# Layer 0 of a four-layer block: table lookups spread over the attention and the feed-forward half, and the loops of the feed-forward exchanged

## What was changed

The indices are cut into 66 pieces of 256 (before: 64 of 264), the down projection's 22 first, then four for each of the eleven hidden tiles of gate and up. The first 30 are looked up in the attention stage, two ahead of block 0's scaling and seven in each block; the other 36 in the feed-forward, one for each pair of hidden tile and token block. Gate and up weights live in a ring of three tiles. The feed-forward runs through the hidden tiles outside and the token blocks inside, and does the down projection at its end. `xn` of all blocks stays in SBUF; since hidden values of all tokens then need room, the last four hidden tiles are written over `x`, which is stored to HBM at the start of the stage and read back for the final sum. The layer norm of block b+1 is done inside block b, with its sums over chunks on GpSimd. The zeroing of `slots_x` in HBM (16 MB, for layer 2) moves from the feed-forward to the attention, after the ninth index load. Loops over blocks in layer 0 are unrolled.

```diff
+    def xn_of(self, b, p):
+        return self.into(b) if self.into else self.both[p % len(self.both)]
...
+    def pooled(self, b):
+        return self.pooled_from == 0 or b >= self.pooled_from
...
-        wf = ctx.enter_context(core.nc.sbuf_tensor("wf", [P, LOOKUPS * LOOKUP], F32))
...
+        xn = sb("xn_all0", [P, C, T])
+        w_down = sb("w_down0", [P, J0, D])
+        w_ring = sb("w_ring0", [P, RING, 2, C, P])
         with ExitStack() as inner:
-            layer0_attention(core, inner, wf)
+            look = Lookup(core, ctx, w_down, w_ring)
+            layer0_attention(core, inner, xn, look)
         with ExitStack() as inner:
-            layer0_ffn(core, inner, wf)
-def layer0_attention(core, ctx, wf):
+            layer0_ffn(core, inner, xn, look)
+RING = 3
+PIECE = 256
+PIECES_DOWN = 2 * J0
+PIECES = PIECES_DOWN + 4 * J0
+PIECES_FIRST = PIECES_DOWN + 4 * (RING - 1)
...
+class Lookup:
...
+        self.idx = sb("idx", [P, self.AHEAD, PIECE], I32)
+        self.bit0, self.bits = sb("bit0", [P, 2, PIECE], I32), sb("bits", [P, 2, 3, PIECE], I32)
+        self.cand = sb("cand", [P, 2, 8, PIECE])
...
+    def place(self, n):
+        if n < PIECES_DOWN:
+            return self.w_down[:, n // 2, n % 2 * PIECE:(n % 2 + 1) * PIECE]
+        j, part = (n - PIECES_DOWN) // 4, (n - PIECES_DOWN) % 4
+        return self.w_ring[:, j % RING, part // 2, 2 * (part % 2):2 * (part % 2) + 2, :].rearrange("p c n -> p (c n)")
+    def fetch(self, sp, n):
+        if n >= self.AHEAD:
+            sp.wait_ge(self.idx_used.sem, n - self.AHEAD + 1)
+        sp.dma_start(self.idx[:, n % self.AHEAD, :], self.core.io["L0_idx"][:, n, :])\
+          .then_inc(self.idx_in[n % self.AHEAD].sem, 16)
+    def candidates(self, act, n):
+        act.wait_ge(self.bit0_ready.sem, n + 1)
+        act.wait_ge(self.stepped.sem, 1)
+        if n >= 2:
+            act.wait_ge(self.kept.sem, n - 1)
+        for q in range(8):
+            m = act.activation(self.cand[:, n % 2, q, :], self.bit0[:, n % 2, :], ACT.Identity,
+                               bias=self.table[:, 2 * q:2 * q + 1], scale=self.step[:, q:q + 1])
+        m.then_inc(self.cand_ready.sem, 1)
+    def steps(self, dve):
+        dve.wait_ge(self.table_in.sem, 16)
+        pairs = self.table[:, :].rearrange("p (n two) -> p n two", two=2)
+        dve.tensor_tensor(self.step[:, :], pairs[:, :, 1], pairs[:, :, 0], ALU.subtract).then_inc(self.stepped.sem, 1)
+    def mask(self, dve, n):
+        p, src = n % 2, self.idx[:, n % self.AHEAD, :]
+        dve.wait_ge(self.idx_in[n % self.AHEAD].sem, 16 * (n // self.AHEAD + 1))
+        if n >= 2:
+            dve.wait_ge(self.picked.sem, 4 * (n - 1))
+        dve.tensor_scalar(self.bit0[:, p, :], src, 1, None, ALU.bitwise_and).then_inc(self.bit0_ready.sem, 1)
+        for q in range(3):
+            m = dve.tensor_scalar(self.bits[:, p, q, :], src, 2 << q, None, ALU.bitwise_and)
+        m.then_inc(self.idx_used.sem, 1)
+    def pick(self, dve, n):
+        if n + 1 < PIECES:
+            self.mask(dve, n + 1)
+        p = n % 2
+        dve.wait_ge(self.cand_ready.sem, n + 1)
+        dve.wait_ge(self.idx_used.sem, n + 1)
+        if n > 0:
+            dve.wait_ge(self.picked.sem, 4 * n)
+        dve.memset(self.hop[:, :], 0.0).then_inc(self.picked.sem, 1)
+        for q, n_out in enumerate((4, 2, 1)):
+            stride = 2 << q
+            dve.wait_ge(self.picked.sem, 4 * n + 1 + q)
+            dve.memset(self.hop[:, :], 0.0)
+            dve.copy_predicated(self.cand[:, p, 0::stride, :],
+                                self.bits[:, p, q, :].unsqueeze(1).to_broadcast([P, n_out, PIECE]),
+                                self.cand[:, p, stride // 2::stride, :]).then_inc(self.picked.sem, 1)
+    def keep(self, pool, n):
+        pool.wait_ge(self.picked.sem, 4 * n + 4)
+        pool.tensor_copy(self.place(n), self.cand[:, n % 2, 0, :]).then_inc(self.kept.sem, 1)
...
-    BLOCK = LOOKUPS // NB
-    FIRST = BLOCK - 3 * C - 1
-    START = [FIRST, FIRST + 4, FIRST + 7, FIRST + 10, BLOCK]
...
-    norm = Norm(core, ctx, 0)
+    norm = Norm(core, ctx, 0, into=lambda b: xn[:, :, b * TB:(b + 1) * TB], pooled_from=1)
...
+    SHARE = (2, 2, 1, 2)
+    BEFORE = PIECES_FIRST - NB * sum(SHARE)
+    assert BEFORE >= 0
+    def pieces(b, oc):
+        first = BEFORE + b * sum(SHARE) + sum(SHARE[:oc])
+        return range(first, first + SHARE[oc])
...
-            with sp.Fori(0, NB) as b:
-                sp.wait_ge(k.xn_ready.sem, b + 1)
-                sp.dma_start(io["xn_saved"].rearrange("(c p) t -> p c t", p=P)[:, :, bass.ds(b * TB, TB)],
-                             norm.xn[:, :, :]).then_inc(xn_out.sem, 16)
-                for i in range(BLOCK):
-                    sp.wait_ge(idx_used.sem, BLOCK * b + i + 1)
-                    fetch(BLOCK * b + (i + AHEAD), i % AHEAD)
-            for n in range(AHEAD):
-                sp.wait_ge(idx_in[n].sem, 16 * (LOOKUPS // AHEAD + 1))
-            sp.wait_ge(xn_out.sem, 16 * NB + 1)
+            for n in range(look.AHEAD, PIECES_FIRST + look.AHEAD):
+                look.fetch(sp, n)
+                if n == 2 * look.AHEAD:
+                    sp.wait_ge(zeroed.sem, 1)
+                    clear_slots(sp, core, zero, cleared)
+            sp.wait_ge(cleared.sem, 64)
         @block.tensor
         def _(pe):
-            def body(b, more):
-                norm.tensor_var(pe, b)
+            pe.wait_ge(k.loaded_first.sem, k.loaded_first.base)
+            norm.tensor_mean(pe, 0)
+            norm.tensor_var(pe, 0)
+            for b in range(NB):
                 grp.wait_block(pe, b)
                 norm.wait_ready(pe, b)
-                pe.wait_ge(k.loaded.sem, k.loaded.base)
+                if b == 0:
+                    pe.wait_ge(k.loaded.sem, k.loaded.base)
                 for g in range(4 * C):
+                    if b + 1 < NB and g == 4:
+                        norm.tensor_mean(pe, b + 1)
+                    if b + 1 < NB and g == 12:
+                        norm.tensor_var(pe, b + 1)
                     grp.wait_free(pe, b, g)
                     oc, which = g // 4, g % 4
                     project(pe, k.ps[:, grp.bank(g), :], lambda c: wa[:, which, c, oc * P:(oc + 1) * P],
-                            lambda c: norm.xn[:, c, :]).then_inc(k.filled.sem, 1)
-                if more:
-                    pe.wait_ge(x_in.sem, 16 * (NB - 1))
-                    norm.tensor_mean(pe, b + 1)
-            pe.wait_ge(k.loaded_first.sem, k.loaded_first.base)
-            norm.tensor_mean(pe, 0)
-            each_block(pe, body)
...
-            act.wait_ge(k.v_chain.sem, k.v_chain.base + 2)
-            with act.Fori(0, NB) as b:
-                act.wait_ge(xn_out.sem, 16 * b + 1)
-                norm.scalar(act, b, lambda: candidates(b, 0, FIRST))
+            act.wait_ge(k.v_chain.sem, k.v_chain.base + 1)
+            norm.scalar_square(act, 0)
+            for n in range(BEFORE):
+                look.candidates(act, n)
+            norm.scalar_root(act, 0)
+            for b in range(NB):
                 for oc in range(C):
-                    candidates(b, START[oc], START[oc + 1])
+                    for n in pieces(b, oc):
+                        look.candidates(act, n)
                     if oc >= 2:
                         grp.wait_emptied(act, b, 4 * (oc - 2) + 3)
                     else:
                     grp.wait_filled(act, b, 4 * oc + 2)
                     act.activation(g_sb[:, oc % 2, :], k.ps[:, grp.bank(4 * oc + 2), :], ACT.Sigmoid,
                                    bias=ba[:, 2, oc:oc + 1]).then_inc(k.emptied_a.sem, 1)
+                    if b + 1 < NB and oc == 1:
+                        norm.scalar_square(act, b + 1)
+                    if b + 1 < NB and oc == 2:
+                        norm.scalar_root(act, b + 1)
         @block.gpsimd
         def _(pool):
...
+            for n in range(BEFORE):
+                look.keep(pool, n)
+            for b in range(NB):
+                if b + 1 < NB:
+                    pool.wait_ge(x_in.sem, 16 * (NB - 1))
+                    norm.pool_x(pool, b + 1)
+                for oc in range(C):
+                    for n in pieces(b, oc):
+                        look.keep(pool, n)
+                    if b + 1 < NB and oc == 1:
+                        norm.pool_squares(pool, b + 1)
...
-            with dve.Fori(0, NB) as b:
-                norm.vector(dve, b, lambda: pick(b, 0, FIRST))
-                chain.start(dve, 2 + b * per_block)
+            dve.memset(zero[:, :], 0.0).then_inc(zeroed.sem, 1)
+            look.steps(dve)
+            look.mask(dve, 0)
+            norm.vector_centre(dve, 0)
+            for n in range(BEFORE):
+                look.pick(dve, n)
+            norm.vector_scale(dve, 0)
+            for b in range(NB):
+                chain.start(dve, 1 + b * per_block)
                 for oc in range(C):
-                    pick(b, START[oc], START[oc + 1])
```

(199 more changed lines are left out.)

100 lines of the change are left out of this document (31 added, 69 removed).

## The computation

```python
def _L0_attn_ref(x, Wq, bq, Wk, bk, Wv, bv, Wg, bg):
    ...
    g = jax.nn.sigmoid(jnp.einsum('bsd,ed->bse', x, Wg) + bg)
    kv_state = jnp.cumsum(k * v, axis=1)
    return q * kv_state * g

def _L0_ffn_ref(x, lut, gate_idx, up_idx, down_idx):
    ...
    def _ghost_linear(x, idx, lut):
        w = lut[idx]
        return jnp.einsum('bsh,oh->bso', x, w)
    gate = _ghost_linear(x, gate_idx, lut)
    up = _ghost_linear(x, up_idx, lut)
    h = jax.nn.silu(gate) * up
    return _ghost_linear(h, down_idx, lut)

xn = _layernorm(x, axis=-1)
x = x + _L0_attn_ref(xn, ...) + _L0_ffn_ref(xn, ...)
```

## Baseline

| what | value |
|---|---|
| median of 3 runs | 4521.35 us (4518.22 to 4521.99) |
| profiled execution | 4516.89 us, span 4515.1 us |
| TensorE busy | 3968.8 us, 88% of the span |
| VectorE busy | 2068.5 us, 46% |
| ScalarE busy | 1324.2 us, 29% |
| GpSimd busy | 278.4 us, 6% |
| first matmul of layer 0's feed-forward | at 418.12 us |

### One profiled run, no edit

One profiled execution on the slowest core, in us unless ns is written; L12 is line 12 of the kernel. 1 busy time (PEld: TensorE's weight loads), 2 busy tenths in 40 slices (PEclk: granted clock), 3 DMA queues, 4 the chain that ended last, 5 costly groups with the idle time before them and its releaser, 6 DMA issues. The chain is left out here.

```text
span 4515.1 us, 51534 instructions
## 1 busy us (share of the span) xinstructions
PE 3968.8 (88%) x19697; PEld 1674.3 (37%) x19880; DVE 2068.5 (46%) x3969; ACT 1324.2 (29%) x1885; POOL 278.4 (6%) x322
## 2 busy tenths in 40 slices
PE   6658999899997997899988639996889999999998
PEld 2223444344443221444457414442223333333333
DVE  7785000121222872322212245654666666676661
ACT  6775000011110352111112102221334444444442
POOL 0000000000000011211100240000000000000000
PEclk8888999899998896899999859996999999999999
DMA  3114100200001100200059752213210210001001
GB/s 108 29 29 156 50 9 0 86 14 14 14 14 24 34 18 33 85 20 15 12 189 353 256 168 77 75 65 82 50 43 20 53 30 23 23 16 30 21 4 38
DMA packets 131191, 268.59 MB, mean 59 GB/s; under 512 B 19540, under 2 KB 62420, under 8 KB 128560
## 3 DMA queue, kind: packets, MB, share of 16 engines
q1 hardware_dynamic: 107312, 216.70, 15.0%
q0 software_dynamic: 12288, 28.21, 2.1%
q10 hardware_dynamic: 11392, 20.98, 1.2%
HBM read 182.11 MB, written 89.06 MB: 60 GB/s over the span
## 5 line engine op out<-in xcount | busy, mean ns | idle before, releaser
L1023 DVE TENSOR_REDUCE part_max<-ps 128x1 f32<-128x512 f32 (+2 forms) x1600 | 897.4, 603 | 481.7 <-PE ps L916 412.9
L1004 ACT ACTIVATE expT<-ps 128x1024 f32<-128x1024 f32 (+3 forms) x800 | 672.9, 893 | 970.6 <-PE ps L951 821.8
L916 PE MATMUL ps<-kst,qst 128*128 128x512 bf16 (+7 forms) x1417 | 431.5, 360 | 44.0 <-DVE part_max L1023 38.3
L945 PE MATMUL ps<-qf,kf 32*128 32x512 f32 (+6 forms) x3200 | 424.4, 601 | 32.0 <-ACT expT L1004 11.6
L283 PE MATMUL ps<-xn,wa 128*128 128x512 f32 x768 | 345.0, 610 | 67.7 <-issue 58.4
L283 PE MATMUL ps<-xn,wf 128*128 128x512 f32 x832 | 359.9, 594 | 10.7 <-DVE wf L1363 10.7
L283 PE MATMUL ps<-xn_in,wf 128*128 128x512 f32 (+1 forms) x704 | 304.9, 595 | 24.0 <-DMA xn_in<-xn_saved 21.3
L965 PE MATMUL ps<-expT,ones 128*32 128x512 f32 (+3 forms) x2560 | 293.3, 530 | 0.0
L434 ACT ACTIVATE cand<-bit,table,step 128x264 f32<-128x264 int32 x512 | 259.2, 594 | 59.0 <-DVE bit L469 59.0
L916 PEld LDWEIGHTS ps<-kst,qst 128*128 128x128 bf16 (+1 forms) x1600 | 134.5, 99 | 303.8 <-DVE part_max L1023 233.8
L283 PEld LDWEIGHTS ps<-xn,wa 128*128 128x128 f32 x768 | 149.4, 196 | 262.8 <-issue 255.0
(11 more groups left out here) (248 smaller groups left out, 4259.6 us busy)
## 6 DMA issues: line engine op xcount, KB each, us to landing
w_exp<-in_L_we SPq DMA_DIRECT2D x64, 768.0 KB, 5.5
slots_x<-zero SPq DMA_DIRECT2D x4, 4096.0 KB, 28.4
xe<-slots_x SPq DMA_DIRECT2D x64, 256.0 KB, 7.4
slots_y<-ye ACTq DMA_DIRECT2D x64, 256.0 KB, 6.5
qst<-q_p SPq DMA_DIRECT2D x128, 128.0 KB, 3.1
q_p<-halves SPq DMA_DIRECT2D x36, 256.0 KB, 2.7
idx<-in_L_idx SPq DMA_DIRECT2D x68, 132.0 KB, 2.1
wf<-in_L_wq SPq DMA_DIRECT2D x3, 2816.0 KB, 17.0
```

The source lines that it names most:

```text
L916: pe.matmul(k.ps[:, bank, 0:width], qst[0:K_M, b % 2, g, i * P:(i + 1) * P], kst[0:K_M, keys, 0 if quads[u].shared else g, c * TB:c * TB + ...
L945: m = pe.matmul(k.ps[:, g, cols], kf[at:at + K_S, keys, j * P:(j + 1) * P], qf[at:at + K_S, slot, cols], start=not diagonal, stop=not whol ...
L1004: act.activation(expT[:, s % 2, heads, span(s)], k.ps[:, heads, span(s)], ACT.Exp, scale=scale).then_inc(exp_done.sem, 1)
L1023: dve.tensor_reduce(part_max[:, b % 2, TPB * g + i, c:c + 1], k.ps[:, bank, 0:width], X_AXIS, ALU.max).then_inc(max_emptied.sem, 1)
```

## Timing with the edit

New time over old: 0.9711, so faster.

The changed kernel takes 4391.52 us (median of 4 runs, 4383.54 to 4398.62) against 4521.62 us before: a ratio of 0.9711, with a 95% interval of 0.9696 to 0.9726. It is faster by 130.1 us. The forecast was 4385 us, with 4352 to 4418 us as its range.

A forecast was written before the change was run, and what follows sets the result against it. The prediction took TensorE to bound both layer 0 stages after the change: 282 us attention + 457 us feed-forward + 2 us = 741 us against 877 us, saving 136 us, so 4385 us, range 4352 to 4418 us.

The forecast's parts named there:

- the lookup set its pace: Layer 0's attention stage before: about 418 us, with VectorE busy 332 us, ScalarE 303 us and TensorE only 272 us.
- TensorE's 21 us at the stage's end: End of layer 0's attention before: TensorE idles 21 us until xn is back from HBM; the change removes this wait.
- TensorE would stop waiting for the norm: Layer 0's attention: TensorE idles 62 us ahead of the variance matmuls before; with 34 pieces fewer, TensorE bounds the stage.
- The size of the stage: Layer 0's attention after the change: 282 us, from projections, sums of the norm, lead, and waits with the drain.
- The one for waits and the drain: Layer 0's attention: some 12 us of waits and the drain of the last chunk, a short index wait included.
- The lead: Start of layer 0's attention: about 30 us until the first xn is there.
- the matmuls of the norm: Layer 0's attention: some 10 us of TensorE for the sums of the norm.
- a short wait for indices: Layer 0's attention: index loads wait briefly behind the 16 MB of zeros, counted within the 12 us of waits and drain.
- the 36 pieces hide: Layer 0's feed-forward: a step takes TensorE 6.9 us, ScalarE and VectorE 4.6 us each; the stage stays at 457 us.
- The four sums at the end: End of layer 0's feed-forward: four sums wait for the last group, adding 2 us.
- The way to the other side: Feed-forward: hand-overs across three engines stretch 36 steps from 6.9 to 11 us, kernel about 4533 us; chance of slower 0.03.
- The total: Layer 0's two stages end at 741 us instead of about 877 us, saving 136 us; kernel likeliest 4385 us.

## Afterwards

### Why the prediction was right

**What set the attention stage before.** The prediction said that the lookup set its pace and that, with 34 of its 64 pieces gone, TensorE would. In the main this is right. The feed-forward began at 418.1 us before and at 292.5 us after, and those 125.7 us are nearly all of the measured 130.1 us. With 34 repeated pieces of lookup added to the attention stage, the feed-forward left as it was and the zeros for layer 2 sent in four parts instead of one go (the paragraph on the zeros says why), the kernel took 4484.87 us against 4387.4 to 4391.5 us of the changed kernel. **The main cause of the gain is that these pieces left VectorE's and ScalarE's order of work in the attention: 93 to 97 us hang on it, of the 130.1 us.** Their own work was 34 x 3.9 = 133 us on VectorE; not all of it shows, since a part ran beside the projections. The projections themselves did not get faster: 229.8 us of matmuls before, 231.0 us after.

One reading behind this was wrong. The prediction put TensorE's 21 us at the stage's end down to `xn` coming back from HBM. VectorE's last sum of the stage ended 15.6 us after the last projection, and only 5.7 us of the 21.3 us were the change of stage and the load. With the 34 repeated pieces, and `xn` kept in SBUF, TensorE still stood 19.4 us there; without them it is 2.8 us.

**The norm.** The prediction took it as given that TensorE would stop waiting for the norm once the pieces were gone; it did not tell the two apart. This step was wrong: they are separate. With the norm put back between the blocks, and only the 30 pieces left in the stage, the kernel took 4459.98 us, 72.6 us more than the changed one beside it and outside the forecast range. Three pieces, centring, squares, root, reciprocal and scaling stand in a row there, and TensorE does no projection for 27 us at each border, against 7 us with the norm inside the block. So the sum held because the change moves the norm too, a reason that the prediction does not give.

The 72.6 us are an upper bound for the norm. That kernel's stage is 70 us longer, and 11.1 us of it come from five pieces ahead of the first projection instead of two; of the rest, a part belongs to the three pieces inside the norm, which no run took out.

The two changes do not add up: 93 to 97 us for the pieces and some 60 us for the norm are together more than the whole of 130 us. Either one alone leaves TensorE waiting for other engines at the borders. Everything but the moved pieces brought 4521.4 - 4484.9 = 37 us, everything but the moved norm 4522.7 - 4460.0 = 63 us (each against the kernel before on the same chip), and the whole change 130 us, 30 us more than these two together. Of these 30 us, 18 us are the later first projections of the two kernels (11.1 and 6.7 us); some 12 to 15 us are left that come only with both. The pieces are worth more than the norm either way, with the rest of the change in place: 63 us against 37 us where one comes alone, 93 to 97 us against 73 us at most where it comes last. No run takes back alone the other parts of the change in this stage: `xn` kept in SBUF, and the norm's sums over chunks on GpSimd, with which the norm's matmuls fell from 40.5 to 18.5 us. They are in the 37 us as well as in the 63 us.

**The size of the stage.** The forecast was 282 us, and the stage took 292.5 us. Two terms were too small. The one for waits and the drain was 12 us and came out at 21.9 us: waits of 7.0, 7.0 and 5.1 us at the three borders and 2.8 us at the end. The lead was 30 us, and the first projection started at 35.4 us. The projections were 231.0 us, as forecast, and the matmuls of the norm some 6 us in blocks 1 to 3, where 10 us were counted. The 19.1 us at the borders come from a wait for all of the block before: TensorE stands until VectorE has read the last bank, although the banks that it writes first have long been free. With a wait for each group's own bank the stage took 267.6 us and the kernel 4369.16 us, 18.2 us less than the changed kernel beside it; the projections alone were 7.8 us shorter, at a granted clock of 0.99 instead of 0.95.

**The zeros ahead of the indices.** The prediction counted a short wait for indices behind the 16 MB of zeros. In the changed kernel it is 0.2 us: four pieces are loaded ahead and a block uses only seven in 65 us. A longer one was near: with the 34 repeated pieces, 15 in a block, and the zeros in one go VectorE stood 19.3 us for one index load, and sending the zeros in four parts took that away and 19.1 us of the stage with it. The Trainium skill, "DMA: Bandwidth & Descriptors", section "Queues, rings and completion order", says that each DMA engine takes the descriptors of a ring in order. By that rule, a load behind the zeros waits for them, and the traces agree: an index load took up to 20.4 us to land there, with a median of 2.1 us.

**The feed-forward.** The prediction said that the 36 pieces hide behind 6.9 us of TensorE a step, and that the stage stays at 457 us. Right: a step lasts 6.86 us, ScalarE idles 2.35 us and VectorE 2.70 us in it, and the stage's matmuls run from 292.5 to 747.4 us without a gap, 455 us against 458.7 us before. The exchange of the loops costs TensorE nothing. It is what lets a lookup be used soon after it is made: gate and up weights of one tile serve all four blocks, so a ring of three tiles suffices. The four sums at the end cost 2.5 us after the last matmul, against 0.8 us for one sum before, near the 2 us forecast.

**The way to the other side** that the prediction named, hand-overs between three engines that stretch a feed-forward step to 11 us, did not occur.

**The total.** Layer 0 ends at 750.0 us in the profile where 741 us were forecast, and at 877.7 us before, where 877 us were read. What is above the forecast is the stage's 10 us; the feed-forward gave 2 us back. Layer 0 gained 127.7 us by the profiles and the kernel 130.1 us; measured once more, the kernel gained 4522.7 - 4387.4 = 135.3 us. So the kernel's time lies 2 to 7 us from its forecast and the stage 10 us from its own; what lies between is the 2 us of the feed-forward and spread between runs.

### What to carry to other kernels

Work that must be done somewhere can go beside a stage in which TensorE is busy for the whole time, as long as its share of a step, hand-overs included, stays below TensorE's: here 36 pieces of lookup left the feed-forward at 455 us. Exchange loops if that makes the product usable in small pieces there. A chain across engines that stands between two blocks can be nearly as dear as an overfull engine (here some 60 us beside 93 to 97 us), and taking out one of the two shows only part of what both give, so look at the idle time of the bound engine at the borders and not at sums of busy time. A wait for a whole block at a border, where a wait for the bank to be written would do, is worth a look once the other causes are gone: here 18 us.

### What the runs showed of the hardware

**A scan takes longer beside GpSimd's adds.** The cumulative sum on VectorE (128x512) took 1.28 us in all sixteen cases before, but 3.18 us in two of sixteen after. Both lie at the border of two blocks, where GpSimd now adds up the chunks of `x`. The timeline of the changed kernel:

```profile
96.94 2.34 POOL L189 TENSOR_TENSOR xs<-x 128x1024 f32<-128x1024 f32 x1
97.19 3.17 DVE L593 TENSOR_TENSOR_SCAN kvs<-ones,carry,kv 128x512 f32<-128x512 f32 x1
99.36 2.06 POOL L191 TENSOR_TENSOR xs<-xs 128x512 f32<-128x512 f32 x1
```

GpSimd's own add of 512 elements takes 2.06 us here, and in the kernel before, in later layers, 1.26 us in the median. With the norm put back between the blocks GpSimd's adds fell beside the scaling of `xn` instead: no scan took longer than 1.29 us, but that scaling took 3.00 us beside an add, where it took 2.29 us without one. The 1.9 us lie in front of VectorE's last read of the bank, for which TensorE waits, so by estimate 1.9 of the 7.0 us at these two borders are this; at the third border, where GpSimd adds nothing, the wait is 5.1 us, 1.9 us less. Whether the scan ran slower or was held up the times do not decide: it ended 1.1 us after GpSimd's first add did (100.36 and 99.28 us), and alone it takes 1.28 us. The Trainium skill, "GPSIMD Engine Reference", section "Specifications", says that GpSimd shares its SBUF interfaces with VectorE and that VectorE instructions with two SBUF inputs contend with it. The scan reads two tensors from SBUF, the scaling two as well, and the 3.17 us against 1.28 us and 3.00 us against 2.29 us agree with that.

**The granted clock fell in waits of 5 to 7 us and not in one of 1.4 us.** Stretches around one border of the changed kernel, where TensorE stood 7.0 us up to 101.28 us (the stretch, its length, busy us and instructions of TensorE, its weight loads, VectorE, ScalarE and GpSimd, then the granted clock, the DMA share and GB/s):

```profile
90.00:94.30 4.30, 4.28 (x10) 1.54 (x9) 4.01 (x13) 4.28 (x10) 0.40 (x1) 1.00 0.11 30
...
98.00:101.30 3.30, 0.01 (x1) 0.02 (x1) 3.23 (x4) 1.96 (x4) 3.22 (x2) 0.50 0.00 0
101.30:104.00 2.70, 2.70 (x3) 1.16 (x4) 2.57 (x9) 0.94 (x2) 0.12 (x1) 0.50 0.00 0
104.00:107.00 3.00, 3.00 (x8) 1.47 (x7) 2.81 (x7) 3.00 (x7) 0.40 (x1) 0.95 0.16 44
```

And of the kernel in which TensorE waits at a border only for the bank that each group writes, where it stood 1.4 us up to 151.35 us:

```profile
149.00:152.00 3.00, 1.63 (x5) 0.60 (x4) 2.79 (x10) 2.98 (x6) 0.40 (x1) 1.00 0.01 3
152.00:155.00 3.00, 3.00 (x9) 1.32 (x8) 2.88 (x7) 2.99 (x6) 1.17 (x2) 1.00 0.14 44
```

In the first kernel the granted clock is 1.00 (2.4 GHz) ahead of the wait, 0.50 (1.2 GHz) from 98.0 to 104.0 us, at the end of the wait and in the first matmuls behind it, and 0.95 in the next stretch. At the third border, behind a wait of 5.1 us, it is 0.50 from 231.6 to 234.6 us. In the second kernel it stays at 1.00. The same shows in the norm's variance matmuls: 885 ns a record in the kernel before, where each group stands behind a wait, and 592 ns in blocks 1 to 3 of the changed kernel, where they follow on other matmuls.

A mean over a stretch says less than it seems to. Over a block it was 0.82 before and 0.95 after, but it counts the idle time too, and the projections took 611 and 613 ns a record: their part of the stage gained nothing from the clock.
